# The second group of x turned by VectorE squares and DMAs, not by TensorE, in an eight-core graph attention kernel

## What was changed

The second group's transposes on TensorE go. ScalarE normalises with the ReLU in it, VectorE transposes the 32x32 squares, sixteen DMAs (ten on SyncE's queue, six on GpSimd's) move them into `hT_full`, and ScalarE and VectorE make the two halves of `hT` from there. Turn 1's first projection takes its low activation pass last. VectorE's list for turn 0 is put in another order, and the exp table and `weight(3)` come earlier on ScalarE. On SyncE's queue the last two raw weights go ahead of three rows.

```diff
+        X_MOVES_SP = MOVES_SP + ((2, 0), (2, 1))
+        X_MOVES_POOL = MOVES_POOL[:4] + ((2, 2), (2, 3))
+
...
             for c in range(CH):
                 sp.wait_ge(lin0_lo[c], 1)
             load_raw(RAWS)
+            sp.wait_ge(x_blocked, GROUP)
+            for side, f in X_MOVES_SP:
+                sp.dma_start(move_out(side, f), move_in(side, f)).then_inc(x_moved_sp, 16)
             load_adj(1)
+            for n in range(RAWS + 1, len(WEIGHTS)):
+                sp.wait_ge(weight_lo[n - RAWS], 1)
+                load_raw(n)
             sp.dma_start(bias_row[:, 1], b_lin[1:2, :].to_broadcast([128, H])).then_inc(row_loaded, 16)
             sp.dma_start(a_row[:, :], ln_a[1:2, :].to_broadcast([128, H])).then_inc(row_loaded, 16)
             sp.dma_start(b_row[:, :], ln_b[1:2, :].to_broadcast([128, H])).then_inc(row_loaded, 16)
-            for n in range(RAWS + 1, len(WEIGHTS)):
-                sp.wait_ge(weight_lo[n - RAWS], 1)
-                load_raw(n)
             for g in MOVED_GROUPS:
                 sp.wait_ge(z_blocked, GROUP * (g + 1))
                 if g:
                     sp.wait_ge(zturn_lo, CH * g)
+                else:
+                    sp.wait_ge(x_moved_lo, CH)
                 for side, f in MOVES_SP:
                     sp.dma_start(move_out(side, f), move_in(side, f)).then_inc(z_moved_sp, 16)
             for done, count, g, first, end in OUT_PARTS:
...
                 for _ in range(products):
                     pe.matmul(bank[:, 3, 0:128], warm_tile[:, :], warm_tile[:, :], start=True, stop=True)
 
-            def x_turn(g, b):
-                pe.wait_ge(x_normed, GROUP * g + b + 1)
-                if g:
-
-                    pe.wait_ge(xturn_lo, GROUP + b if b else 1)
+            def x_turn(b):
+                pe.wait_ge(x_normed, b + 1)
                 for c in range(CH):
-                    mm = pe.transpose(x_turn_bank(g, b)[:, c * 128:(c + 1) * 128],
-                                      z[g][:, b, c * 128:(c + 1) * 128], ident[:, :])
+                    mm = pe.transpose(x_turn_bank(b)[:, c * 128:(c + 1) * 128],
+                                      z[0][:, b, c * 128:(c + 1) * 128], ident[:, :])
                 mm.then_inc(xturn_mm, 1)
 
             def wait_hT(t, half, b=None):
                 g = group_of(t)
-                if layer_of(t) == 0:
-                    pe.wait_ge((xturn_hi, xturn_lo)[half], GROUP * g + (GROUP if b is None else b + 1))
+                if t == 0:
+                    pe.wait_ge((xturn_hi, xturn_lo)[half], GROUP if b is None else b + 1)
+                elif t == 1:
+                    pe.wait_ge((x_moved_hi, x_moved_lo)[half], CH)
                 else:
                     pe.wait_ge((zturn_hi, zturn_lo)[half], CH * (g + 1))
 
...
-                return first == 0 and (t == LAST - 1 and k == 0 or t == LAST and k < 2)
+                return first == 0 and (0 < t < LAST and k == 0 or t == LAST and k < 2)
...
                 bank_wait(t, k, first)
-                for ws, hs in PASSES:
+                for ws, hs in LATE_LOW if late(t, k, first) else PASSES:
                     mm = project_pass(t, k, first, end, ws, hs)
...
 
             warm(WARM)
             pe.wait_ge(const_ready, 1)
-            x_turn(0, 0)
-            x_turn(0, 1)
+            x_turn(0)
+            x_turn(1)
             first_linears()
             linear(0, 3)
             for k in range(BLOCKS):
                 project(0, k)
-                if 1 <= k < GROUP:
-                    x_turn(1, k - 1)
-            x_turn(1, GROUP - 1)
             first_scores()
             for t in range(1, LAST):
 
...
+            def x_moved_high(c):
+                act.wait_ge(x_moved_sp, 16 * len(X_MOVES_SP))
+                act.wait_ge(x_moved_pool, 16 * len(X_MOVES_POOL))
+                act.activation(columns(hT[1][HI][:, c, :]), moved(hT_full[:, c]), ACT.Copy).then_inc(x_moved_hi, 1)
+
...
             def x_normalise(b):
 
                 act.wait_ge(x_shifted, b // 2 + 1)
-                act.activation(z[1][:, b, :], x_in[1][:, b, :], ACT.Identity, bias=x_shift[:, b:b + 1],
+                act.activation(z[1][:, b, :], x_in[1][:, b, :], ACT.Relu, bias=x_shift[:, b:b + 1],
                                scale=x_rstd[:, 1, b:b + 1]).then_inc(x_normed, 1)
 
             def z_moved_high(g, c):
...
+            x_turn(1)
             first_linear_weight(1)
             x_square_root(0, 2, 3)
             x_turn_in_parts(2)
             x_square_root(0, 3, 4)
-            x_turn(0, 3)
+            x_turn(3)
             weight(1)
             weight(2)
             x_square_root(1, 0, 2)
             project(0, 0)
             x_normalise(0)
+            x_square_root(1, 2, 4)
             x_normalise(1)
-            project(0, 1)
-            x_turn(1, 0)
-            project(0, 2)
-            x_square_root(1, 2, 4)
-            x_turn(1, 1)
             x_normalise(2)
             x_normalise(3)
-            x_turn(1, 2)
+            project(0, 1)
+            project(0, 2)
+            touch_exp()
+            weight(3)
             project(0, 3)
             act.wait_ge(const_ready, 2)
             linear(0, 0)
...
             linear(0, 2)
             project(0, 5)
             linear(0, 3)
-            x_turn(1, 3)
+            for c in range(CH):
+                x_moved_high(c)
             act.wait_ge(vec_loaded, VECS)
-            weight(3)
-            touch_exp()
             exponent(0, 0)
             exponent_high(0, 0)
             exponent(0, 1)
...
+            def x_block(b):
+
+                dve.wait_ge(x_normed, GROUP + b + 1)
+                dve.transpose(z_blocks[:, :, b, :], z[1][:, b, :].rearrange("p (j q) -> p j q", q=SQUARE)
+                              ).then_inc(x_blocked, 1)
+
+            def x_moved_low(c):
+                dve.wait_ge(x_moved_hi, c + 1)
+                dve.tensor_tensor(columns(hT[1][LO][:, c, :]), moved(hT_full[:, c]),
+                                  columns(hT[1][HI][:, c, :].bitcast(f32)), ALU.subtract).then_inc(x_moved_lo, 1)
+
...
             x_moment(0, 3)
             x_reciprocal(0, 3, 4, 4)
             x_normalise(3)
-            x_turn(0, 2)
-            x_turn(0, 3)
+            x_turn(2)
+            x_turn(3)
             weight_low(1)
             x_statistics(1, 0)
             x_moment(1, 0)
             x_statistics(1, 1)
             x_moment(1, 1)
+            x_statistics(1, 2)
+            x_moment(1, 2)
             x_reciprocal(1, 0, 2, 5)
             x_shift_of(0, 2, GROUP + 1)
+            x_statistics(1, 3)
+            x_moment(1, 3)
             project(0, 0)
+            x_reciprocal(1, 2, 4, 6)
+            x_shift_of(2, 4, GROUP + 2)
+            for b in range(GROUP):
+                x_block(b)
             weight_low(2)
             project(0, 1)
-            x_turn(1, 0)
-            x_statistics(1, 2)
-            x_moment(1, 2)
-            x_statistics(1, 3)
-            x_moment(1, 3)
+            project(0, 2)
             dve.wait_ge(bias_loaded, 16)
             linear_sum(0, 0)
-            x_reciprocal(1, 2, 4, 6)
-            x_shift_of(2, 4, GROUP + 2)
-            x_turn(1, 1)
-            project(0, 2)
             linear_sum(0, 1)
-            x_turn(1, 2)
-            project(0, 3)
             linear_sum(0, 2)
             linear_sum(0, 3)
+            project(0, 3)
+            project(0, 4)
             linear_low(0, 0)
+            project(0, 5)
+            linear_low(0, 1)
             choose(0)
-            project(0, 4)
-            linear_low(0, 1)
-            project(0, 5)
             linear_low(0, 2)
-            x_turn(1, 3)
             linear_low(0, 3)
+            x_moved_low(0)
+            x_moved_low(1)
             dve.wait_ge(vec_loaded, VECS)
             score_mask(0, 0)
+            x_moved_low(2)
             score_add(0, 0)
             exponent_mask(0, 0)
             score_mask(0, 1)
...
                     pool.wait_ge(zturn_lo, CH * g)
+                else:
+                    pool.wait_ge(x_moved_lo, CH)
                 for side, f in MOVES_POOL:
...
             first_linear_weight(1)
             pool.wait_ge(x_normed, 3)
             first_linear_weight(2)
+            pool.wait_ge(x_blocked, GROUP)
+            for side, f in X_MOVES_POOL:
+                pool.dma_start(move_out(side, f), move_in(side, f)).then_inc(x_moved_pool, 16)
             weight_low(RAWS)
             weight_low(RAWS + 1)
             for t in range(LAST - 1):
```

More of the change, by code:

```diff
@@ L164, in columns, with x_turn_bank @@
             return by_batch.rearrange("p (b s q) -> p s b q", b=GROUP, s=SIDES)
-        def x_turn_bank(g, b):
-            return bank[:, (TURN_BANK, 0, 1, 2)[b] if g == 0 else TURN_BANK]
+        def x_turn_bank(b):
+            return bank[:, (TURN_BANK, 0, 1, 2)[b]]
         x0_loaded = sems("x0_loaded", GROUP)
@@ L233, in adj_gnn_kernel @@
         ctx_normed_dve = sem("ctx_normed_dve")
```

(32 more changed lines are left out.)

## The computation

```python
h = jnp.maximum(_layernorm(x, axis=-1), 0.0)              # x: (64, 128, 384)
for l in range(2):
    m_left = jnp.einsum('bsh,oh->bso', h, W_left[l])
    m_right = jnp.einsum('bsh,oh->bso', h, W_right[l])
    u_left = jnp.einsum('bih,bjh->bij', h, m_left) / temper
    u_right = jnp.einsum('bih,bjh->bij', h, m_right) / temper
    u = u_left * adj_tri + u_left * diag_mask + u_right * jnp.swapaxes(adj_tri, 1, 2)
    delta_exp_u = jnp.exp(u) * adj
    attention = delta_exp_u / (jnp.sum(delta_exp_u, axis=2, keepdims=True) + 1e-10)
    h_lin = jnp.einsum('bsh,oh->bso', h, W_lin[l]) + b_lin[l]
    ctx = jnp.matmul(attention, h_lin)
    h = jax.nn.relu(_layer_norm(ctx, ln_a[l], ln_b[l]))
return x + h
```

## The kernel as it stood

| | |
|---|---|
| Time, median of 3 runs | 120.84 us (120.83 to 121.48) |
| The profiled execution: time, span | 121.01 us, 118.8 us |
| Spans of the 8 cores | 118.1 to 118.8 us |
| Mean granted TensorE clock of the cores | 0.982 to 0.994 |
| TensorE matmuls busy (PE) | 110.3 us, 93% of the span |
| VectorE / ScalarE / GpSimd busy | 94.6 / 62.4 / 27.4 us |
| VectorE busy from 20 to 32 us | 11.40 of 12.00 us |
| Chain that ended last, share of TensorE | 85% |

### Profiler output for the unedited kernel

The page is one execution under the profiler, slowest core; times in us unless marked ns, Lnnn a source line. Parts: engine busy times, 40 slices in busy tenths (PEclk is TensorE's granted clock), DMA queues, the critical chain, the costliest instruction groups (busy, mean ns, idle before and its releaser), DMA issues.

```text
span 118.8 us, 1896 instructions; the slowest of 8 cores (118.1 to 118.8 us)
## 1 busy us (share of the span) xinstructions
PE 110.3 (93%) x651; PEld 99.9 (84%) x651; DVE 94.6 (80%) x230; ACT 62.4 (53%) x132; POOL 27.4 (23%) x49
## 2 busy tenths in 40 slices
PE   6888999999999999999999999999999999999900
PEld 6756988878998888999988888999999999999700
DVE  0667587989856988968796999977989999688791
ACT  5153448495954528216995172419976214743640
POOL 6055000000170470590000305900011300023070
PEclk9999999999999999999999999999999999999997
DMA  3899989756920000162000001720000030300303
GB/s 96 165 277 291 289 233 260 177 106 102 279 73 0 6 0 0 33 167 68 0 0 6 0 0 36 176 53 0 6 3 0 0 132 0 138 0 0 132 0 133
DMA packets 10776, 10.21 MB, mean 86 GB/s; under 512 B 1808, under 2 KB 10512, under 8 KB 10768
## 3 DMA queue, kind: packets, MB, share of 16 engines
q1 hardware_dynamic: 9968, 9.12, 28.2%
q0 software_dynamic: 512, 0.79, 2.7%
q10 hardware_dynamic: 288, 0.20, 0.5%
HBM read 6.95 MB, written 1.57 MB: 72 GB/s over the span
## 4 chain that ended last, share of the span: by engine, by line
PE 85%; DMA 5%; DVE 3%; SPq 1%; issue 1%; POOL 1%; ACT 0%; DVEq 0%; ACTq 0%
PE bank L376 42%; PE bank L443 17%; PE bank L501 15%; PE bank L571 7%; DMA x_in<-in_x_dram 5%; PE bank L451 2%; PE bank L353 2%; SPq L293 1%; SPq L285 1%; DVE bank L1115 1%; DVE x_bn L918 0%; POOL c_root L1366 0%; DVE bank L1104 0%; DVE z L938 0%; DVE z L1133 0%
## 5 line engine op out<-in xcount | busy, mean ns | idle before, releaser
L376 PE MATMUL bank<-hT,w 128*128 128x512 f32 (+1 forms) x270 | 53.1, 350 | 0.0
L376 PEld LDWEIGHTS bank<-hT,w 128*128 128x128 f32 x270 | 43.4, 188 | 6.4
L708 ACT ACTIVATE nT<-bank 128x512 fp32r<-128x512 f32 (+1 forms) x30 | 15.2, 511 | 20.9 <-PE bank L376 20.9
L443 PE MATMUL bank<-w,hT 128*128 128x384 f32 x117 | 22.1, 337 | 0.0
L443 PEld LDWEIGHTS bank<-w,hT 128*128 128x128 f32 x117 | 20.0, 188 | 0.5 <-ACT hT L656 0.2
L971 DVE TENSOR_TENSOR nT<-bank,nT 128x512 fp32r<-128x512 f32 (+1 forms) x30 | 16.9, 576 | 2.1 <-ACT nT L708 1.8
L501 PE MATMUL bank<-nT,hT 128*128 128x256 f32 x144 | 18.5, 283 | 0.0
L501 PEld LDWEIGHTS bank<-nT,hT 128*128 128x128 f32 x144 | 18.1, 191 | 0.0
L714 ACT ACTIVATE h_lin<-lin_full 128x384 fp32r<-128x384 f32 x15 | 7.5, 521 | 9.9 <-DVE lin_full L979 9.9
L1353 POOL TENSOR_TENSOR w<-w_raw,w 128x1152 fp32r<-128x1152 f32 x2 | 5.4, 2709 | 25.8 <-ACT w L648 25.8
L1361 POOL DMA_DIRECT2D hT_full<-z_blocks x16 | 8.9, 562 | 8.5 <-DVE z_blocks L959 8.5
(11 more groups left out here) (88 smaller groups left out, 125.6 us busy)
## 6 DMA issues: line engine op xcount, KB each, us to landing
x_in<-in_x_dram SPq DMA_DIRECT2D x8, 192.0 KB, 8.0
w_raw<-in_L_gnn_W_left_dram SPq DMA_DIRECT2D x2, 576.0 KB, 7.6
w_raw<-in_L_gnn_W_right_dram SPq DMA_DIRECT2D x2, 576.0 KB, 11.4
out_dram<-z SPq DMA_DIRECT2D x3, 384.0 KB, 2.5
hT_full<-z_blocks SPq DMA_DIRECT2D x16, 48.0 KB, 2.2
hT_full<-z_blocks POOLq DMA_DIRECT2D x16, 48.0 KB, 2.1
w_raw<-_L_gnn_W_lin_turned_dram SPq DMA_DIRECT2D x3, 192.0 KB, 5.6
w_raw<-_L_gnn_W_lin_turned_dram SPq DMA_DIRECT2D x1, 576.0 KB, 13.3
```

Of the source, the lines that this page charges most:

```text
L376: mm = pe.matmul(project_bank(k, first, end), w[ws][:, layer, m, o, c * 128:(c + 1) * 128], hT[g][hs][:, o, first * S:end * S], start=(ope ...
L443: mm = pe.matmul(linear_bank(t, b)[:, 0:H], hT[g][hs][:, c, b * S:(b + 1) * S], w[ws][:, layer, LIN, c, :], start=(i == 0 and not own_bias ...
L708: act.activation(nT[HI][:, c, first:end, m, :], project_bank(k, first, end).rearrange("p (b i) -> p b i", i=S), ACT.Copy).then_inc(project ...
```

## On the chip

The kernel now needs 1.1% less time.

The changed kernel takes 119.69 us (median of 4 runs, 119.47 to 120.19) beside 121.12 us for the kernel before: a ratio of 0.9894 with a 95% interval of 0.9854 to 0.9934. So it is about 1% faster. Ratios and intervals here go by the fast runs alone, so they are not quite the quotients of the medians given beside them.

The account below looks back on a forecast made before the run. TensorE, without a gap from 20 to 46 us, was taken to set the time. Transposes -1.0, right weights +0.5 and moved copy +0.3 gave about -0.2 to -0.3 us: 120.5 us predicted, between 119.5 and 121.9.

Parts of the forecast that it names:

- What bounds the kernel: TensorE between 20 and 46 us: no gaps, so only work taken from it or waits given to it move the end.
- The transposes' price: TensorE, second group's twelve transposes: a set of three costs about 0.24 us, so four sets removed save about 1.0 us.
- 0.5 us for the right weights: Block transposes precede the right weights' low half on VectorE; it arrives about half a microsecond after projection 3 wants it.
- 0.3 us for the moved copy: Ten moves on one queue put its low halves near 35 us, slightly after the next turn wants them: another 0.3 us.
- The strongest way to a slower kernel: VectorE's 2 us delay turn 1's context statistics and last low projections; TensorE waits 2 us or so, kernel about 122 us.
- VectorE's 2 us of extra work: Ahead of the first score work: three new low halves from the moved copy, 0.69 us each, about 2 us more.
- the earlier exp table load frees nothing: The exp table load, made earlier, frees nothing that TensorE waits for; no size given.
- the class faster by over 1%: Outcome class for the whole kernel's time: faster by over 1%, chance 0.13.
- the class within 1%: Outcome class for the whole kernel's time: within 1% of the kernel before, chance 0.67.

Follow-up runs that it names:

- the second, 0.992: The changed kernel once more, nothing edited, beside the kernel before on one chip: 120.6 us against 121.51, ratio 0.992 (0.9886 to 0.9954).

## Afterwards

### Why the prediction was right in its range and too cautious in its sum

**What bounds the kernel: right.** It said that TensorE runs without a gap where the change acts, so that only work taken from it, or waits given to it, move the end. All stretches behind turn 1's second linear are unchanged (57.20 us before, 57.18 after), so a microsecond saved on TensorE in turn 0 arrives at the end whole.

**The main cause of the 1% is the twelve transposes that TensorE no longer makes: 0.8 of the 1.0 to 1.3 us.** With them put back on TensorE in their old places, unused, and the rest of the change kept, the stretch from the first projection to the first score goes from 12.75 to 13.84 us (13.90 before the change), the sum of the stretches from 93.17 to 93.98 us (93.94 before), and the time from 0.989 or 0.992 of the kernel before to 0.9965 of it. With the transposes and their halves kept, and the change's loads, orders and early table load put on the kernel before, it was 1.15% slower.

**The transposes' price was mis-sized.** It said 0.24 us a set and 1.0 us for four, from the distance of two starts, 0.48 us, less one matmul. The matmul right behind a set has its start recorded early (its record is 0.48 us long, the one ahead of the set 0.40), so the two starts hide part of the set. Period to period it is 22.54 - 20.11 = 2.43 us for nine matmuls and a set, against 2.10 for nine matmuls in the chain of waits: 0.33 us. The chain of waits has the same 0.33, 1.38 us for four with a wait of 0.06 in one. Not all of it came in: the last set had stood where ScalarE and VectorE make the last projection's halves, and with it gone the scores wait for them, which cost 0.15 us between turn 0's first score and turn 1's first projection. With the transposes put back, that stretch fell from 4.55 to 4.39 us, against 4.40 before the change.

**Two waits of TensorE were put into the sum, 0.5 us for the right weights and 0.3 us for the moved copy; the first was 0.13 us and the second did not come.** The 0.5 was given without its working. The right weights' low half behind the square transposes did hold TensorE, but ended at 22.84 us: the weight loads waited 0.32 us and the matmuls ran 0.13 us over their pace. The moved copy's low halves were put near 35 us, and the last was done at 33.59 us. Turn 1, begun at 32.44 us with the low pass last, wanted it six matmuls of 0.233 us later, at 33.84 us. The margin is 0.25 us: with the usual order of passes the stretch from turn 1's first projection to its first linear took 15.33 us in place of 14.72, so this part of the change pays for the moved copy.

**The strongest way to a slower kernel, VectorE's extra work delaying turn 1's scores by 2 us or so, was the right mechanism at an eighth of the size.** VectorE's 2 us of extra work were not all absorbed: turn 1's first linear and scores took 3.97 us against 3.71. With zeros in place of the three extra subtractions the stretch fell to 3.71 us on three cores; the other five waited longer for the last raw weight, 1.72 to 3.33 us against 0.83 to 0.96. On TensorE's side it comes to 1.15 us less up to the first score, 0.15 and 0.26 us given back, and 0.03 us from the two stretches that hardly moved: 0.77 us, where the forecast had 0.2 to 0.3.

**That the earlier exp table load frees nothing missed what moved with it.** By the timeline the table load alone is off the path; no run moved it alone. But weight(3), the rounding of a weight by ScalarE, moved with it, and its place sets when GpSimd subtracts. In the old place GpSimd's 2.82 us subtraction falls on VectorE's subtraction of the moved copy, which goes from 0.69 to 2.82 us, and the kernel takes 123.08 us, 1.2% more than the kernel before. Part of that is clock: in the profiled execution the slowest core's granted clock fell to 0.55 and 0.59 for 4 us behind the wait. So the gain exists only because that part of the change came with the others. Here the Trainium skill bears on the rows, in SBUF — State Buffer, section Who interferes with whom: a VectorE instruction with two SBUF inputs contends with a GpSimd instruction that reads SBUF. By that rule, the trace agrees: both inputs of the stretched subtraction lie in SBUF, and the predicated copy with its data in PSUM took 0.43 us beside the same GpSimd instruction, 0.42 us without it.

**Where the rest of the gain lies, and what stays open.** The ratios, 0.989 and 0.992, stand for 1.3 and 1.0 us; TensorE's stretches hold 0.77. Another 0.4 us lies outside the spans, and no term of the forecast was for it. In the kernel before, a run's time is 2.15 to 2.28 us longer than the longest span of its eight cores; in the changed kernel it is 1.71 to 1.82. With the transposes put back, unused, it stays at 1.73 to 1.81, and with the transposes kept and the change's loads, orders and early table load put on the kernel before it is 2.14 to 2.25. So it goes with the route through squares and moves, or with something that came with that route, and not with TensorE's transposes. What makes it, no run shows. An earlier start of the first projection is not the reason: its mean is 15.38 us in the kernel before, and 15.07 and 15.61 us in two profiles of the changed one.

**How much of it was luck.** The range was 119.5 to 121.9 us, and 119.69 us lies close to its lower end. The first ratio, 0.9894, falls in the class faster by over 1%, which had a chance of 0.13; the second, 0.992, falls in the class within 1%, which had 0.67. The sum was off in each of its terms, and the 0.4 us outside the spans were not in it.

### What to carry to other kernels

Where TensorE has no gap, price small work on it from period to period, not from the two starts beside it, and count the whole price as gain only after asking which in-order list takes the work instead. Moving work between engines moves third parties too: here a weight's rounding sets when GpSimd reads SBUF, and the ten moves in SyncE's queue delay a weight that is wanted 19 us after the first of them. A part of a change that looks idle should be undone alone before it is called so, and tried alone on the kernel before: the same early table load and weight saved over 2 us in one surrounding, and in the other, with a new order of VectorE's list, came with a loss of 1 us. And where a time moves by more than the stretches do, compare time and span first: here 0.4 us lay outside the spans of both kernels, where no engine's work shows.

### What the runs showed of the hardware that was not expected

With the table load and the weight's rounding in their old place, a VectorE subtraction of two SBUF operands (128x512) that started 0.55 us after a GpSimd subtraction of SBUF operands lasted 2.82 us in place of 0.69, and ended 0.55 us behind GpSimd's end: it nearly stood still for as long as GpSimd ran, and GpSimd's own instruction was hardly longer (2.82 against 2.71 us). In the changed kernel VectorE's work beside GpSimd from 25.36 to 28.07 us reads PSUM for the most part. The one subtraction of two SBUF operands there (h_lin, 128x384) took 1.24 us in place of 0.55 and ended at 28.49 us, behind GpSimd too; the next instruction then waited 0.23 us for ScalarE, so part of that was slack.

A wait of TensorE can cost more than itself. Behind the same 1.76 us wait seven cores lost 2.0 us in the stretch, and one lost 3.6 us, its granted clock at 0.55 and 0.59 over the next 4 us.

Stretches of a saturated TensorE that hold no wait repeat to about 0.02 us over cores and executions, while whole times spread by 0.5 us and more. A cause of 0.1 us is read from the stretches of one profile, where a dozen timed runs leave an interval of 0.4 us either way.
